# A rebuilt front of the prologue, with the second batch's low parts made by GpSimd

## The edit

The weight pieces get a ring of eight buffers in place of four, and the loads a fixed order (four pieces, the constants, four pieces, four token tiles, the last pieces, the other rows). VectorE scales and shifts the context tiles itself, in two instructions each. The key product `K` and its normalisation `k` become separate events, and products use the banks `ph`, `pa` and `py` by a table. ScalarE copies out the values and the per-head products `m`. For `W8` to `W15` ScalarE copies both the high part and a whole f32 copy out of psum, the latter into `wo_raw`, and GpSimd subtracts one from the other. The event `n0` stands ahead of `W10`.

```diff
-RAW_RING = 4
+RAW_RING = 8
-FRONT = ("m0 m1 D0 E0 A1 N2 W0 W1 W2 W3 B1 ... w1 f3 W10 W11 W12 W13 W14 W15 G3 n0 w2 w3 w4 w5 a0 r2 r3")
+FRONT = ("P0 P1 P2 P3 t0 t1 t2 c0 K0 K1 P4 P5 P6 P7 k0 V0 X0 V1 K2 k1 P8 P9 P10 P11 A0 N1 Q1 V2 k2 B0 C0 b0 "
+         "m0 m1 D0 E0 A1 N2 W0 W1 r0 r1 W2 W3 B1 ... w1 f3 n0 W10 W11 W12 W13 W14 W15 G3 w2 w3 w4 w5 a0 r2 r3")
 def prologue_schedule():
-    out = [("P", i) for i in range(4)] + [("t", i) for i in range(3)] + [("P", i) for i in range(4, 8)]
-    out += [("c", 0), ("K", 0)] + [("P", i) for i in range(8, 12)]
-    out += [("K", 1), ("V", 0), ("X", 0), ("V", 1), ("K", 2), ("V", 2)]
-    out += [("A", 0, 0), ("N", 0, 1), ("Q", 0, 1), ("B", 0, 0), ("C", 0, 0)]
+    out = []
...
-        raw = [ARENA[:, 4096 + i * 1024:5120 + i * 1024] for i in range(RAW_RING)]
+        raw = [ARENA[:, i * 1024:(i + 1) * 1024] for i in range(RAW_RING)]
...
+        for name, i, bank in (("K", 0, ("py", 0)), ("K", 1, ("py", 2)), ("V", 0, ("ph", 0)), ("V", 1, ("pa", 0)),
+                              ("K", 2, ("py", 0)), ("V", 2, ("py", 2))):
+            KV_BANK.update({(name, i, h): (bank[0], bank[1] + h) for h in range(2)})
...
                 if at >= DENSE_RING:
-                    sp.wait_ge(pe_kv, KV["W", CT + at - DENSE_RING] + 1)
+                    sp.wait_ge(w_split, at - DENSE_RING + 1)
...
-            sp.wait_ge(raw_lo, Q_PIECES)
+            for i in range(K):
+                load_piece(i)
+            for dst, src in rest[6:]:
+                sp.dma_start(dst, src).then_inc(s_const, 16)
+            for i in range(K, KV_PIECES):
+                load_piece(i)
+            for j in range(4):
+                load_x(0, j)
+            for i in range(KV_PIECES, Q_PIECES):
+                load_piece(i)
+            for dst, src in rest[2:6]:
+                sp.dma_start(dst, src).then_inc(s_rows, 16)
+            sp.wait_ge(raw_lo, KV_PIECES)
             sp.dma_start(wo_raw, t["L0_xattn_wo"].rearrange("(c p) n -> p c n", p=P)).then_inc(s_wo, 16)
...
-            sp.wait_ge(kv_done, KV["W", CT + 1] + 1)
+            sp.wait_ge(w_split, 2)
             sp.dma_start(wp_rows[:, first], WP1[:, first]).then_inc(s_wst[0], 16)
...
-            sp.wait_ge(kv_done, KV["W", B * CT - 1] + 1)
+            sp.wait_ge(w_split, CT)
... GpSimd
-            for i in range(3):
-                pool.wait_ge(ctx_norm, i + 1)
-                ch(pool.tensor_tensor(ctx_t[i], ctx_t[i], g1r, ALU.mult))
-                ch.wait()
-                pool.tensor_tensor(ctx_t[i], ctx_t[i], b1r, ALU.add).then_inc(ctx_aff, 1)
+            def split_second(i):
+                pool.wait_ge(w_free, 2 * i + 2)
+                hi, lo = (wp[1][h][:, i, :] for h in range(2))
+                pool.tensor_tensor(lo, wo_raw[:, i, :], hi, ALU.subtract).then_inc(w_split, 1)
... ScalarE
+                elif name == "V":
...
+                            act.activation(vctx[i][:, n], src, ACT.Copy, scale=QK_BACK).then_inc(v_free, 1)
...
+                elif name == "m":
...
+                    act.activation(mT[0:HD, b, 4 * h:4 * h + 4, 0:HD], src[0:HD, :, 0:HD], ACT.Copy)
+                    act.activation(mT[HD:P, b, 4 * h:4 * h + 4, HD:P], src[HD:P, :, HD:P], ACT.Copy).then_inc(m_free, 1)
+                elif name == "W" and i >= CT:
+                    act.wait_ge(pe_kv, KV[name, i] + 1)
+                    act.activation(wp[1][0][:, i % CT, :], kv_view((name, i)), ACT.Copy, scale=WS).then_inc(w_free, 1)
+                    act.activation(wo_raw[:, i % CT, :], kv_view((name, i)), ACT.Copy, scale=WS).then_inc(w_free, 1)
... VectorE
             for i in range(3):
-                TS(ctx_t[i], ctx_t[i], mv[:, i, 0:1], stat[:, 0, i:i + 1], ALU.subtract, ALU.mult).then_inc(ctx_norm, 1)
+                ch(STT(ctx_t[i], ctx_t[i], mv[:, i, 0:1], g1r, ALU.subtract, ALU.mult))
+            v.wait_ge(s_crow, 1)
+            ch.wait()
+            for i in range(3):
+                STT(ctx_t[i], ctx_t[i], stat[:, 0, i:i + 1], b1r, ALU.mult, ALU.add).then_inc(ctx_aff, 1)
...
-                elif name == "V":
...
-                            TS(vctx[i][:, n], src, QK_BACK, None, ALU.mult).then_inc(kv_done, 1)
...
-                elif name == "m":
...
-                    v.tensor_copy(mT[0:HD, b, 4 * h:4 * h + 4, 0:HD], src[0:HD, :, 0:HD])
-                    v.tensor_copy(mT[HD:P, b, 4 * h:4 * h + 4, HD:P], src[HD:P, :, HD:P]).then_inc(kv_done, 1)
-                elif name == "W":
+                elif name == "W" and i < CT:
                     v.wait_ge(act_kv, KV_ACT[name, i] + 1)
                     hi, lo = (wp[i // CT][h][:, i % CT, :] for h in range(2))
                     STT(lo, bank_of("W", i), WS, hi, ALU.mult, ALU.subtract).then_inc(kv_done, 1)
```

More of the change, by code:

```diff
@@ L321, in walk @@
                 yield from PLAN[g][p]
-    AUX_ORDER = [e for e in PRO if e[0] in AUX] + [e for e in walk() if e[0] in AUX]
+    AUX_ORDER = [e for e in PRO if e[0] in AUX and e[0] != "k"] + [e for e in walk() if e[0] in AUX]
     U = {e: n for n, e in enumerate(AUX_ORDER)}
@@ L533, in build @@
         s_const = sem("consts_loaded")
-        s_ctx = sem("ctx_loaded")
+        s_rows = sem("rows_loaded")
+        s_ctx = [sem(f"ctx_loaded{i}") for i in range(3)]
         s_ctxz = sem("ctx_zeroed")
@@ L551, in build @@
         s_crow = sem("const_rows")
-        ctx_norm = sem("ctx_normed")
+        v_free = sem("values_out")
+        m_free = sem("products_out")
+        w_free = sem("second_raised")
+        w_split = sem("second_split")
         ctx_aff = sem("ctx_affine")
@@ L670, in raw_down, with kv_list @@
             return mraw[n % 2][:, 1024:2048].rearrange("p (f n) -> p f n", f=2)
-        def kv_list():
+        def kv_list(k_at="K"):
             out = []
@@ L676, in kv_list @@
                 i = i[-1]
-                if name == "c":
-                    out += [(name, 0), (name, 1), (name, 2)]
+                if name in "Kk":
+                    name = "K" if name == k_at else ""
                 if name in ("K", "V"):
                     out += [(name, i, 0), (name, i, 1)]
-                elif name in ("t", "m", "W"):
+                elif name in ("t", "m", "W", "c"):
                     out.append((name, i))
@@ L685, in build, with kv_view @@
         KV = {e: n for n, e in enumerate(kv_list())}
-        def kv_at(e):
-            return KV[e] % 4 if e[0] not in ("m", "W") else KV[e] % (4 if e[0] == "W" and e[1] >= 10 else 2)
+        KV_BANK = {("c", 0): ("pa", 0), **{("t", i): ("py", i) for i in range(3)}, **{("m", i): ("py", i % 2) for i in range(4)},
+                   **{("W", i): ("py", i % (4 if i >= 10 else 2)) for i in range(B * CT)}}
+        for name, i, bank in (("K", 0, ("py", 0)), ("K", 1, ("py", 2)), ("V", 0, ("ph", 0)), ("V", 1, ("pa", 0)),
+                              ("K", 2, ("py", 0)), ("V", 2, ("py", 2))):
+            KV_BANK.update({(name, i, h): (bank[0], bank[1] + h) for h in range(2)})
+        def kv_view(e):
+            name, q = KV_BANK[e]
+            return {"ph": ph, "pa": pa, "py": py}[name][:, q, :]
         BEFORE, user = {}, {}
         for name, *i in PRO:
-            es = {"c": [("c", n) for n in range(3)], "K": [("K", i[0], h) for h in range(2)],
+            es = {"K": [("K", i[0], h) for h in range(2)],
                   "V": [("V", i[0], h) for h in range(2)]}.get(name, [(name, *i)])
@@ L695, in build, with second @@
                 if e in KV or e in U:
-                    at = ("py", kv_at(e)) if e in KV else PRO_BANK[name]
+                    at = KV_BANK[e] if e in KV else PRO_BANK[name]
                     BEFORE[e] = user.get(at)
                     user[at] = e
-        KV_ACT = {e: n for n, e in enumerate(e for e in kv_list() if e[0] in ("t", "K", "W"))}
+        def second(e):
+            return e[0] == "W" and e[1] >= CT
+        KD, VF, MF = ({e: n for n, e in enumerate(e for e in kv_list("k") if e[0] in names and not second(e))}
+                      for names in ("tcKW", "V", "m"))
+        KV_ACT = {e: n for n, e in enumerate(e for e in kv_list("k") if e[0] in ("t", "K", "W") and not second(e))}
         def row0(c, j):
@@ L732, in load_dense @@
                 else:
-                    sp.wait_ge(kv_done, KV["t", i] + 1 if i < 3 else KV["c", 2] + 1)
+                    sp.wait_ge(kv_done, KD["t", i] + 1 if i < 3 else KD["c", 0] + 1)
                 sp.dma_start(dense_view(i), dense[i][0]).then_inc(s_dn[at], 16)
@@ L752, in _ @@
             for b in range(B):
-                sp.dma_start(ctx_t[b], ctx_d[b, 0:P, :]).then_inc(s_ctx, 16)
+                sp.dma_start(ctx_t[b], ctx_d[b, 0:P, :]).then_inc(s_ctx[b], 16)
             sp.wait_ge(s_ctxz, 1)
             for b in range(B):
-                sp.dma_start(ctx_t[2][32 * b:32 * b + REST, :], ctx_d[b, P:CTX, :]).then_inc(s_ctx, 16)
+                sp.dma_start(ctx_t[2][32 * b:32 * b + REST, :], ctx_d[b, P:CTX, :]).then_inc(s_ctx[2], 16)
             rest = []
@@ L929, in _ @@
```

(117 more changed lines are left out.)

34 lines of the change are left out of this document (4 added, 30 removed).

## What the kernel has to compute

```python
def _l2norm(x): return x / jnp.maximum(jnp.sqrt(jnp.sum(x * x, -1, keepdims=True)), 1e-12)
# _L0_xattn_ref(Q = layernorm(x), K = V = ctx): 16 heads of 64, no softmax
Qn, Kn, Vn = (_layernorm(a, ln1_g, ln1_b) for a in (Q, K, V))
q, k, v = split(Qn @ wq), split(Kn @ wk), split(Vn @ wv)
attn = jnp.einsum('bhqd,bhkd->bhqk', _l2norm(q), _l2norm(k))
out = jnp.einsum('bhqk,bhkd->bhqd', attn, v)
x1 = Q + out @ wo + bo
xa = x1 + gelu(_layernorm(x1, ln2_g, ln2_b) @ w1 + b1) @ w2 + b2
x = x + jnp.tanh(g_xattn[0]) * xa
x = x + jnp.tanh(g_ffn[0]) * _L0_ffn_ref(_layernorm(x), ...)  # 8 experts, 256 tokens each per batch
```

## Where the time went without the edit

| what | before |
| --- | --- |
| median of 3 runs | 1868.13 us (1867.27 to 1868.13) |
| the profiled execution's own time | 1868.91 us |
| its span | 1867.0 us |
| TensorE matmuls busy | 1774.1 us, 95% |
| VectorE busy | 1260.4 us, 68% |
| ScalarE busy | 678.4 us, 36% |
| GpSimd busy | 424.1 us, 23% |
| granted TensorE clock, mean | 0.989 |

### Profiler output for the unedited kernel

The page is one execution under the profiler, slowest core; times in us unless marked ns, Lnnn a source line. Parts: engine busy times, 40 slices in busy tenths (PEclk is TensorE's granted clock), DMA queues, the critical chain, the costliest instruction groups (busy, mean ns, idle before and its releaser), DMA issues.

```text
span 1867.0 us, 25607 instructions
## 1 busy us (share of the span) xinstructions
PE 1774.1 (95%) x9460; PEld 872.7 (47%) x9460; DVE 1260.4 (68%) x2959; ACT 678.4 (36%) x1033; POOL 424.1 (23%) x319
## 2 busy tenths in 40 slices
PE   4777999999999999999999999999999999999997
PEld 2343444444444444444444444666665444444443
DVE  7778786876867767867888777787654454544442
ACT  3113332233222332332222255544644444444442
POOL 3213231322322313232223101212122030303021
PEclk9889999999999999999999999999999999999998
DMA  6203342332333423423322358455682454555541
GB/s 207 90 12 91 91 108 68 74 68 57 68 74 102 80 68 57 74 51 74 74 60 52 72 165 246 130 157 157 185 187 87 128 147 133 144 130 147 126 128 23
DMA packets 283993, 195.59 MB, mean 105 GB/s; under 512 B 191378, under 2 KB 238114, under 8 KB 283614
## 3 DMA queue, kind: packets, MB, share of 16 engines
q1 hardware_dynamic: 276702, 177.18, 36.2%
q0 software_dynamic: 7168, 16.78, 4.7%
HBM read 120.52 MB, written 27.26 MB: 79 GB/s over the span
## 4 chain that ended last, share of the span: by engine, by line
PE 73%; DVE 19%; ACT 3%; issue 2%; DMA 1%; POOL 1%; SPq 0%; POOLq 0%; ACTq 0%; DVEq 0%
PE ph L1773 29%; PE py L1808 29%; PE pa L1773 12%; DVE sb_hreg L1601 2%; DVE sb_nwt L1224 1%; DVE sb_wp L1366 1%; DVE sb_nwt L1222 1%; DVE sb_qreg L1262 1%; DVE sb_nwt L1226 1%; DVE sb_nwt L1253 1%; PE py L1773 1%; PE pa L1905 1%; DVE sb_wp L1360 1%; DVE sb_w L1237 1%; ACT sb_sq L1100 1%
## 5 line engine op out<-in xcount | busy, mean ns | idle before, releaser
L1808 PE MATMUL py<-sb_w,sb_hreg 128*128 128x512 f16 x2412 | 558.0, 380 | 13.2 <-DVE sb_hreg L1601 13.1
L1773 PE MATMUL ph<-sb_arena,sb_w 128*128 128x512 f16 (+1 forms) x2664 | 560.6, 361 | 1.6 <-DVE sb_wp L1713 1.6
L1601 DVE SCALAR_TENSOR_TENSOR sb_hreg<-sb_hreg 128x512 f16<-128x512 f32 (+1 forms) x304 | 218.8, 720 | 378.8 <-ACT sb_hreg L1162 377.9
L1773 PEld LDWEIGHTS ph<-sb_arena,sb_w 128*128 128x128 f16 x2664 | 259.0, 98 | 270.5 <-DVE sb_wp L1713 1.8
L1808 PEld LDWEIGHTS py<-sb_w,sb_hreg 128*128 128x128 f16 x2412 | 233.2, 98 | 289.8 <-DVE sb_hreg L1601 19.2
L1157 ACT ACTIVATE sb_hreg<-ph,sb_b1m 128x256 f32<-128x256 f32 (+1 forms) x176 | 100.4, 570 | 365.5 <-PE ph L1773 365.4
L1153 ACT ACTIVATE sb_hreg<-ph,sb_b1d 128x512 f32<-128x512 f32 x128 | 87.4, 683 | 271.8 <-PE ph L1773 271.6
L1773 PE MATMUL pa<-sb_wq_wp,sb_xT 128*128 128x512 f16 x768 | 174.8, 384 | 9.5 <-DVE sb_xT L1247 6.2
L1162 ACT ACTIVATE sb_hreg<-sb_hreg 128x512 f16<-128x512 f32 (+1 forms) x304 | 170.9, 562 | 9.7
L1007 POOL DMA_INDIRECT out_dram<-sb_arena,sb_rows_out x32 | 52.3, 1634 | 468.9 <-DVE sb_arena L1623 461.9
L1773 PE MATMUL pa<-sb_wq_wp,sb_qreg 128*128 128x512 f16 x672 | 149.6, 379 | 1.5 <-DMA sb_qreg<-sb_wp 1.2
(11 more groups left out here) (260 smaller groups left out, 1818.7 us busy)
## 6 DMA issues: line engine op xcount, KB each, us to landing
sb_wp<-in_L_ffn_W_dram SPq DMA_DIRECT2D x150, 512.0 KB, 4.5
sb_xin<-in_x_dram SPq DMA_DIRECT2D x32, 256.0 KB, 2.7
out_dram<-sb_arena SPq DMA_DIRECT2D x32, 256.0 KB, 2.2
z_scratch<-sb_z SPq DMA_DIRECT2D x29, 256.0 KB, 2.2
sb_z<-in_L_xattn_w_dram SPq DMA_DIRECT2D x12, 256.0 KB, 3.4
sb_rows<-in_L_ffn_b_dram SPq DMA_DIRECT2D x11, 256.0 KB, 5.4
sb_arena<-in_L_xattn_wk_dram SPq DMA_DIRECT2D x4, 512.0 KB, 8.4
sb_arena<-in_L_xattn_wv_dram SPq DMA_DIRECT2D x4, 512.0 KB, 4.0
```

The costliest lines, as they stand in the source:

```text
L1601: STT(hT[:, i, 1, 0:N], gf[:, i, 0:N], HS, hT[:, i, 0, 0:N], ALU.mult, ALU.subtract).then_inc(h_split, 1)
L1773: x = mm(out, lhs(a, k), rhs(b, k), start=(k == 0 and i == 0), stop=(k == n - 1 and i == 2))
L1808: x = mm(py[:, q, :], hT[:, s % 2, a, j * P:(j + 1) * P], w_of(b), start=(s == 0 and i == 0), stop=(s == FT - 1 and i == 2))
```

## Measured

Change in run time: -1.0%.

The kernel with the change takes 1847.65 us, the median of 4 runs (1845.91 to 1851.56), against 1867.7 us before. The ratio is 0.9896, with a 95% interval of 0.9879 to 0.9913: 20 us, or 1.0%, faster. The profiled execution took 1845.91 us, the fastest of the four, with a span of 1843.0 us.

What follows compares the result with a forecast made beforehand. VectorE was taken to bound the stretch up to the first down product at 182.4 us, with TensorE nearly full behind it. 19 + 9.5 - 2 = 26.5 us off takes 1868 to 1842 us, range 1831 to 1853.

Steps and rivals of the forecast that it cites:

- 19 us in the front: Up to the first query product: that product, at 74.24 us before, was to come near 55, 19 us sooner.
- 9.5 in the back: From first query to first down product: VectorE loses per-head product copies and eight low parts, about 9 to 10 us.
- 2 for contention: Charge of 2 us against the gain: GpSimd's subtractions slowing VectorE, and TensorE's bank waits on two ScalarE copies.
- The context turned 10 us sooner, the first query product near 55: Kernel start: six VectorE instructions replace GpSimd's context scaling (14.83 to 26.45 us); context about 10 us sooner, query product near 55.
- The deeper ring: Kernel start: loads starting in a deeper ring, counted within the 19 us of the front without its own size.
- the walk: VectorE's new order: constants near 20 us, two key normalisations and token statistics near 45, last pieces near 49, third key near 56.
- the copies of the per-head products: Back stretch: VectorE loses these copies, twice 1.7 us, as part of the 9 to 10 us.
- The eight low parts of the second batch: Back stretch: VectorE loses these low parts, 5.1 us with 1.9 us of waits, within the 9 to 10 us.
- GpSimd's subtractions may slow VectorE, 2 us: Back stretch: GpSimd's eight subtractions may slow VectorE instructions beside them; 2 us charged together with TensorE's bank waits.
- The other half of the charge: Back stretch: TensorE's bank waits on two ScalarE copies instead of one, within the same 2 us.
- The strongest way to be slower: Loads and GpSimd's queue stall tiles, prologue gains nothing, first dense phase waits for weights: 1874 us; chance of slower 0.04.

## Looking back

### Why the prediction was right, and where it was not

The forecast was 1842 us (1831 to 1853) by a sum of 19 us in the front, up to the first query product, and 9.5 in the back, from there to the first down product, less 2 for contention. The measured 1847.65 lies in the range, and the direction was right; the gain, 20 us, is three quarters of the forecast 26.5. Nearly all of it is front: 20.0 us up to the first query product, and 1.1 us behind it where 7.5 were forecast.

**Main cause.** The kernel is faster because the first query product starts 20.0 us sooner (74.24 to 54.23), and with it the first down product, 21.1 us sooner. Kernels with one part undone divide this. ScalarE's copies of values and per-head products, in place of VectorE's, are worth 7.1 us by the medians; VectorE's scaling of the context, in place of GpSimd's, 5.9 us; the new order of events, 4 to 5.5 us; the three together 14.8. By the ratios of the means these are 6.7, 4.1, 3.0 and 13.5 us, each known to some 4 to 5 us. Some 5 us more (4 to 8 by the interval) remain when all three are undone, and the trace shows as many where the context's statistics start: at 3.5 us (3.7 in the changed kernel), with the scale and shift rows still loading, in place of 9.7. This last part is read from the trace; no run undid it alone.

**"The context turned 10 us sooner, the first query product near 55": both were met, the second in part by luck.** The last context tile is turned at 14.21 us in place of 26.50, the key product starts at 18.90 in place of 29.03, 10.1 sooner, and the query product at 54.23. The cause was half of what I named. I put the 10 us down to VectorE taking over GpSimd's scaling; with GpSimd scaling again the key product still started at 23.80. Only 4.9 of the 10.1 us are the scaling; the trace puts the other 5.2 down to statistics that no longer wait for the rows, which the forecast did not count. Against that, steps of the walk came later than I said: the last weight pieces were split at 53.5 us where I had 49, and the third key was normalised at 63.3 where I had 56. The deeper ring, which I counted in, moved nothing that shows: with four buffers the kernel took 1847.89 us.

**"About 9 to 10 us of VectorE's chain goes in the back": the step that failed.** From the first query product to the first down product 108.2 us became 107.1. The new order puts the third key's normalisation into this stretch, ahead of the first turn of a normalised query tile, which costs 2.7 us (12.1 became 14.8). From that turn on, 96.0 us became 92.3, 3.7 less. Part of this is the copies of the per-head products: from VectorE's addition that ends the second token tile's attention to the third's it is 18.0 to 18.4 us in the three profiled kernels with these copies on VectorE, 16.7 to 17.0 in four with them on ScalarE, and 15.5 in the changed kernel, where TensorE's granted clock was also higher (1.00 from 116 to 118 us, against 0.50 in the same stretch of the changed kernel with four buffers).

The eight low parts of the second batch, the larger half of that term, pay nothing: with them back on VectorE the kernel took 1845.47 us, no longer than with the change. I took their 5.1 us of busy time and 1.9 us of waits for time on the path. In the kernel before, four of them stand inside GpSimd's scaling of the last tile, which the path needed anyway:

```profile
166.67 2.48 DVE L1713 SCALAR_TENSOR_TENSOR sb_wp<-py,sb_wp 128x512 f16<-128x512 f32 x4
166.84 1.26 POOL L959 TENSOR_TENSOR sb_xn<-sb_xn,sb_rows 128x512 f32<-128x512 f32 x1 [4.14 <-DVE sb_xn L1354]
...
168.18 1.26 POOL L961 TENSOR_TENSOR sb_xn<-sb_xn,sb_rows 128x512 f32<-128x512 f32 x1
...
170.90 0.60 PE L1766 MATMUL ph<-sb_ident,sb_xn 128*128 128x128 f32 x4
...
173.12 5.34 PE L1773 MATMUL ph<-sb_arena,sb_w 128*128 128x512 f16 x24 [1.62 <-DVE sb_wp L1713]
```

The scaling ends at 169.44 us, and TensorE turns the tile at 170.90, behind products that had waited for low parts. From the end of this scaling to the first hidden product (the last line) it is 3.7 us before, 2.7 us with the change and 5.4 us with the low parts put back. So the move took at most 2.7 us off the path, not 7, and the stretch behind took more than that away: from the hidden product to the first down product it is 9.6 us with the change and 5.2 us with the low parts back.

**"GpSimd's subtractions may slow VectorE, 2 us": the mechanism was right, the size too small.** Four splits of dense weights and one of a token tile took 6.9 us on the chain of the changed kernel (151.63 to 158.57) where five such at 0.68 us would take 3.4, and VectorE's gated sum of the last token tile, beside the first subtractions, took 1.64 us in place of 0.75. That is 4.4 us. The Trainium skill, in "GPSIMD Engine Reference", section "Key points", says that GpSimd shares its SBUF interfaces with VectorE, and that the VectorE instructions that contend are those in a 2-port performance mode or with two SBUF inputs. This trace agrees for two inputs: splits with two SBUF inputs went from 0.68 to between 1.64 and 1.76 us, while the one that reads psum and SBUF stayed at 0.69 and the statistics, with one SBUF input, at 0.67. A scaling with one SBUF tensor input slowed as well, from 0.54 to 1.48 us beside GpSimd; no trace shows the mode it ran in. The other half of the charge, TensorE waiting for psum banks behind two ScalarE copies, held nothing on the path: its last second-batch product ended at 143.8 us, before GpSimd's scaling of the last tile began at 146.1.

In the kernel before, the same splits were slow too (5.6 us for the four of dense weights, 9.3 us from the hidden product to the first down product), beside GpSimd's work on the next chunk's first tile, 173.55 to 178.40 us. The change does that work earlier, and the 5.2 us with the low parts back on VectorE show what this could give, some 4 us; GpSimd's subtractions took its place. The move of that work was not undone by itself.

**The strongest way to be slower** was a first dense phase that waits for weights behind GpSimd's splits. It did not come: from the first down product to the end it is 1681.7 us, against 1684.6 before.

### What to carry to other kernels

Before a piece of work is moved off the engine that bounds a stretch, look in the chain, not in the group's busy time, at what that engine would do in its place; the part of the work that fills a wait for a third engine is free where it is (here a group of 7 us held the path by 2.7). Moving elementwise work to GpSimd beside a VectorE that reads two SBUF tensors can hand back all that it gains: here 4.4 us. At a kernel's start, do first what needs only the data that land first, and keep waits of an in-order engine behind the work that does not need them.

### What the hardware showed beside this

**A VectorE instruction can last until GpSimd's ends.** In the changed kernel, timeline of GpSimd and VectorE:

```profile
58.79 1.26 POOL L961 TENSOR_TENSOR sb_qb_xh<-sb_qb_xh,sb_rows 128x512 f32<-128x512 f32 x1
58.89 1.19 DVE L1263 TENSOR_SCALAR sb_nwt<-sb_nwt 128x16 int32<-128x16 int32 x1
60.12 0.18 DVE L1266 TENSOR_TENSOR sb_nwt<-sb_nwt 128x16 f32<-128x16 f32 x1
```

The instruction on 16 elements takes 1.19 us in place of 0.18 and ends at 60.08, with GpSimd's at 60.05. So a small step of a reciprocal root can cost as much as GpSimd's whole instruction.

**The clock at the entry of the dense phases.** The first 12 matmuls of the down product took 2.75 us in four of the profiled kernels (the changed one, and it with the low parts, with the copies, or with copies, context scaling and order put back), where TensorE had waited 0 to 1.96 us ahead of them, and 4.45 to 5.30 us in the other four (the kernel before, and the changed one with the context's scaling, the ring of four or the old order put back), where it had waited 2.70 to 3.94. In the kernel before, the granted clock from 182.40 to 187.40 us, about these 12, is 0.50, the lower of its two levels, 1.2 and 2.4 GHz; in the changed kernel, from 161.31 to 166.31 us, it is 1.00. From the first down product to the end of the span it is 1681.1 to 1681.8 us in the first four and 1683.1 to 1685.5 in the others. So of the 24 us that separate the two profiled spans, 2.5 (5.30 less 2.76) are not the prologue's length but the clock at its end. This is read from one profile of each kernel; no run isolated it. In two of the others (the context's scaling or the old order put back) the 12 matmuls explain only 1.7 us of the difference; some of the rest goes with a granted clock of 0.99 in a later stretch of 200 us, where the changed kernel has 1.00.

```profile
150.00:160.00 10.00, 7.91 (x28) 3.38 (x28) 7.78 (x7) 5.91 (x10) 9.92 (x8) 0.70 0.19 52
160.00:170.00 10.00, 7.39 (x27) 3.08 (x28) 5.24 (x8) 2.55 (x5) 3.56 (x3) 0.83 0.70 210
170.00:180.00 10.00, 10.00 (x48) 4.53 (x47) 6.07 (x18) 3.23 (x6) 0.00 (x0) 1.00 0.85 263
```

These are slices of the changed kernel with a ring of four (busy time of TensorE, its weight loads, VectorE, ScalarE, GpSimd, then the granted clock, the share and the rate of the DMA): the clock is at 0.70 and 0.83 about the first down product at 162.61 us and full from 170 on.
